# Second attention layer with query-major weights transposed by TensorE, first-layer attention weights loaded behind the inputs, a warm-up of 32 products and a new order of work

**Trace summary.** How to read it: one execution, slowest core, us unless ns; L and a number is a source line. 1 busy time by engine, 2 the same in 40 slices (tenths; PEclk the granted TensorE clock), 3 DMA queues, 4 the chain that set the end, 5 groups by cost and what they waited for, 6 DMA issues and landing times.

```text
span 136.5 us, 2737 instructions; the slowest of 8 cores (135.0 to 136.5 us)
## 1 busy us (share of the span) xinstructions
PE 120.6 (88%) x963; PEld 82.2 (60%) x963; DVE 98.7 (72%) x289; ACT 81.3 (60%) x150; POOL 43.6 (32%) x81
## 2 busy tenths in 40 slices
PE   7999999978999988578999899999989999998700
PEld 7937688854679884355487345445755667656500
DVE  0044159899699959896946866896789799987872
ACT  3036271490228994323996788987699789663430
POOL 7930000030004270349700043232200861715371
PEclk9999999999999999999999999999999999999995
DMA  3999810000000000000000000187000000010003
GB/s 83 216 296 297 272 73 0 0 0 2 0 5 0 0 2 0 0 5 0 0 7 0 0 2 2 43 235 192 2 0 5 0 0 5 0 38 19 0 2 98
DMA packets 4450, 6.50 MB, mean 48 GB/s; under 512 B 497, under 2 KB 3441, under 8 KB 4178
## 3 DMA queue, kind: packets, MB, share of 16 engines
q1 hardware_dynamic: 3874, 5.51, 14.4%
q10 hardware_dynamic: 416, 0.40, 1.4%
q0 software_dynamic: 144, 0.39, 1.0%
HBM read 4.20 MB, written 0.52 MB: 35 GB/s over the span
## 4 chain that ended last, share of the span: by engine, by line
PE 68%; ACT 12%; DVE 10%; POOL 4%; issue 3%; POOLq 0%; DVEq 0%; ACTq 0%
PE side L1772 8%; PE sc L1755 6%; PE sc L1734 5%; PE sc L1520 4%; PE sc L1599 4%; PE side L1619 4%; PE side L1534 3%; ACT probs L781 3%; PE side L1665 3%; PE sc L1619 3%; PE sc L1732 2%; PE sc L1749 2%; PE side L1582 2%; DVE low L1104 2%; ACT low L718 2%
## 5 line engine op out<-in xcount | busy, mean ns | idle before, releaser
L1296 DVE TENSOR_TENSOR probs<-sc,neg_heads 128x1024 f32<-128x1024 f32 x15 | 18.0, 1220 | 2.3 <-PE sc L1734 1.3
L781 ACT ACTIVATE probs<-sc 128x1024 f32<-128x1024 f32 x17 | 17.1, 1018 | 2.5 <-PE sc L1755 2.4
L781 ACT ACTIVATE probs<-probs 128x1024 f32<-128x1024 f32 x15 | 15.5, 1054 | 2.8 <-DVE probs L1296 2.7
L1772 PE MATMUL side<-probs,v 128*32 128x256 f32 x224 | 14.8, 385 | 0.0
L1734 PE MATMUL sc<-Qs,Ks 99*128 99x256 bf16 x64 | 11.8, 274 | 0.5 <-DVE probs L1296 0.4
L514 POOL TENSOR_TENSOR pos<-pos,neg 128x512 f32<-128x512 f32 x3 | 3.8, 1271 | 23.6 <-ACT neg L703 23.6
L1619 PE MATMUL side<-h,att 128*128 128x257 f32 x40 | 9.9, 382 | 0.0
L1772 PEld LDWEIGHTS side<-probs,v 128*32 128x32 f32 x224 | 5.9, 109 | 6.0 <-issue 2.7
L569 POOL TENSOR_SCALAR var<-mv 128x2 f32<-128x2 f32 (+2 forms) x10 | 2.3, 230 | 22.2 <-DVE mv L1230 22.2
L1755 PE MATMUL sc<-Qf,Kf 17*128 17x256 f32 x128 | 9.2, 400 | 0.2 <-ACT probs L781 0.2
L554 POOL TENSOR_TENSOR low<-low,neg_T 128x512 f32<-128x512 f32 x4 | 4.6, 1158 | 13.2 <-DVE low L1113 13.2
(11 more groups left out here) (261 smaller groups left out, 288.2 us busy)
## 6 DMA issues: line engine op xcount, KB each, us to landing
probs<-in_adj_cols_dram SPq DMA_DIRECT2D x1, 1024.0 KB, 9.3
probs<-in_adj_rows_dram SPq DMA_DIRECT2D x1, 1024.0 KB, 12.4
Qs<-att SPq DMA_DIRECT2D x5, 128.0 KB, 3.4
xT<-in_x_cols_dram SPq DMA_DIRECT2D x2, 256.0 KB, 5.1
x_nat<-in_x_dram SPq DMA_DIRECT2D x2, 256.0 KB, 12.1
Ks<-att SPq DMA_DIRECT2D x4, 128.0 KB, 3.2
Wqkv<-in_L_gnn_w_qkv_dram SPq DMA_DIRECT2D x1, 320.0 KB, 11.8
Wfc<-in_L_gnn_W_fc_dram ACTq DMA_DIRECT2D x1, 256.0 KB, 5.6
```

Of the source, the lines that this page charges most:

```text
L781: nc.scalar.activation(dst, src, ACT.Exp, scale=SCALE).then_inc(S["probs_ready"][s], 1)
L1296: nc.vector.tensor_tensor(kept, made, masks, ALU.add).then_inc(S["masked_ready"][s], 1)
L1772: last = nc.tensor.matmul(side(f"acc_{u}", s)[e * STRIP:(e + 1) * STRIP, 0:HN], v[s][:, j, g, e, :], probs[:, u % 2, e, j * HN:(j + 1) * H ...
```

**Old kernel.**

| what | value |
|---|---|
| device time, median of 3 runs | 139.04 us (138.66 to 139.27) |
| the profiled execution, device time | 138.35 us |
| its span, slowest core (all cores 135.0 to 136.5 us) | 136.5 us |
| TensorE matmul (PE) busy | 120.6 us, 88% |
| VectorE (DVE) busy | 98.7 us, 72% |
| ScalarE (ACT) busy | 81.3 us, 60% |
| GpSimd (POOL) busy | 43.6 us, 32% |
| chain that ended last, by engine | PE 68%, ACT 12%, DVE 10%, POOL 4% |
| granted TensorE clock, mean of a core | 0.980 to 0.986 |

**Task.**

```python
def _gat(inp, adj_mask, W, a):
    h = jnp.matmul(inp, W)
    F_ = h.shape[-1]
    f1 = jnp.matmul(h, a[:F_, 0])
    f2 = jnp.matmul(h, a[F_:, 0])
    e = jax.nn.leaky_relu(f1[:, :, None] + f2[:, None, :], ALPHA)
    if adj_mask is not None:
        e = jnp.where(adj_mask[None, :, :] > 0, e, NEG_INF)
    att = jax.nn.softmax(e, axis=2)
    return jax.nn.elu(jnp.einsum('bij,bjf->bif', att, h))

out = jax.nn.relu(jnp.matmul(x, mlp1_w) + mlp1_b); residual = out
out = jax.nn.elu(_gat(jax.nn.relu(out), None, W_fc, a_fc)) + residual
out = jax.nn.relu(jnp.matmul(out, mlp2_w) + mlp2_b); residual = out
out = jax.nn.elu(_gat(jax.nn.relu(out), adj, W_hand, a_hand)) + residual
x = _layernorm(x + jax.nn.relu(out))
...
# then x = _layernorm(x + L1(x)): masked attention of 8 heads, layer norm, feed-forward, layer norm
```

**Modification.** The second layer's weights are made query-major. VectorE's `neighbour_max` already leaves key term plus mask in `low`; ScalarE takes two exponentials of it with the row terms as biases (`exp_branches2`), VectorE takes the larger (`larger_branch2`), TensorE transposes the 16 tiles of 128x128 (`transpose_att2`), and VectorE and ScalarE copy two banks each back to SBUF (`keep_att2T`, `copy_att2T`) for `attend2`. The row terms, their transposes, the branch, the mask additions and the unmasking of empty rows go (the last to a branch of the head scores that is taken only when the scores are out of range); the row terms are four VectorE operations for both samples. The first layer's attention weights are loaded by the SyncE queue behind the transposed inputs and not by ScalarE's. `WARM_UP` falls from 46 to 32. The banks of PSUM and the order of steps on every engine are new.

```diff
+KEPT_BY_ACT = ((0, 1), (0, 3), (1, 1), (1, 3))
 INPUT_BY_PRODUCT = ((0, 2), (1, 0), (1, 1), (1, 2))
-WARM_UP = 46
+WARM_UP = 32
...
+        def att2T_kept(s, t):
+            on_act = (s, t) in KEPT_BY_ACT
+            kept = sum(((s, q) in KEPT_BY_ACT) == on_act for q in range(t + 1))
+            name = f"att2T_{int(on_act)}_kept"
+            return S[name][s], kept
...
+            def load_fc():
+                sp.dma_start(Wfc[:, :, 2:2 + H], W_fc.rearrange("(k p) n -> p k n", p=P)).then_inc(Wfc_loaded, 16)
...
             load_xT(0)
             load_rows()
             load_xT(1)
+            load_fc()
             load_adjacency()
             load_hand()
             load_weights()
...
-            def row_terms2(s):
-
-                step, done = S["s2_ready"][s], 6
-                pool.wait_ge(S["h2_copied"][s], count("h2_copied", s, 2))
-                pool.wait_ge(S["fmax2_ready"][s], count("fmax2_ready", s, T))
-                nc.gpsimd.tensor_tensor(s2[s][:, :], h2[s][:, :, 0], fmax2[s][:, :], ALU.add).then_inc(step, 1)
-                nc.gpsimd.tensor_scalar(f2s[s][:, :], h2[s][:, :, 1], ALPHA, None, ALU.mult
-                                        ).then_inc(S["f2s_ready"][s], 1)
-                pool.wait_ge(step, count("s2_ready", s, done, 1))
-                nc.gpsimd.tensor_scalar(m2[s][:, :], s2[s][:, :], 0.0, 1.0 - ALPHA, ALU.max, ALU.mult
-                                        ).then_inc(step, 1)
-                nc.gpsimd.tensor_scalar(row2[s][:, 1, :], h2[s][:, :, 0], ALPHA, None, ALU.mult).then_inc(step, 1)
-                nc.gpsimd.tensor_scalar(s2[s][:, :], s2[s][:, :], ALPHA, None, ALU.mult).then_inc(step, 1)
-                pool.wait_ge(step, count("s2_ready", s, done, 4))
-                nc.gpsimd.tensor_tensor(m2[s][:, :], m2[s][:, :], s2[s][:, :], ALU.add).then_inc(step, 1)
-                pool.wait_ge(step, count("s2_ready", s, done, 5))
-                nc.gpsimd.tensor_tensor(m2[s][:, :], m2[s][:, :], neg_empty[:, :], ALU.add).then_inc(step, 1)
-                pool.wait_ge(step, count("s2_ready", s, done, 6))
-                nc.gpsimd.tensor_tensor(row2[s][:, 0, :], h2[s][:, :, 0], m2[s][:, :], ALU.subtract
-                                        ).then_inc(S["row2_ready"][s], 1)
-                nc.gpsimd.tensor_tensor(row2[s][:, 1, :], row2[s][:, 1, :], m2[s][:, :], ALU.subtract
-                                        ).then_inc(S["row2_ready"][s], 1)
-
-            def mask_arguments2(s, j):
-                pool.wait_ge(S["arg2_ready"][s], count("arg2_ready", s, T, j + 1))
-                pool.wait_ge(masks_T_set, 1)
-                nc.gpsimd.tensor_tensor(low[s][:, j, :], low[s][:, j, :], neg_T[:, j, :], ALU.add
-                                        ).then_inc(S[f"argm2_{j // 2}_ready"][s], 1)
...
-                act.dma_start(Wfc[:, :, 2:2 + H], W_fc.rearrange("(k p) n -> p k n", p=P)).then_inc(Wfc_loaded, 16)
...
-            def low_branch2(s, j):
-                act.wait_ge(S["rows2_made"][s], count("rows2_made", s, 2, 1))
-                nc.scalar.activation(low[s][:, j, :], side("R2_rows", s), ACT.Identity,
-                                     bias=f2s[s][:, j:j + 1]).then_inc(S["low2_ready"][s], 1)
-
-            def exp_att2(s, j):
-                signal = f"argm2_{j // 2}_ready"
-                act.wait_ge(S[signal][s], count(signal, s, 2, j % 2 + 1))
-                nc.scalar.activation(att[s][:, j, :], low[s][:, j, :], ACT.Exp).then_inc(S["att2_ready"][s], 1)
+            def exp_branches2(s, t):
+                act.wait_ge(S["row2_ready"][s], count("row2_ready", s, 2))
+                nc.scalar.activation(att[s][:, t, :], low[s][:, t, :], ACT.Exp, bias=row2[s][:, 0, t:t + 1]
+                                     ).then_inc(S["branches2_ready"][s], 1)
+                nc.scalar.activation(low[s][:, t, :], low[s][:, t, :], ACT.Exp, bias=row2[s][:, 1, t:t + 1],
+                                     scale=ALPHA).then_inc(S["branches2_ready"][s], 1)
+
+            def copy_att2T(s, t):
+                act.wait_ge(S["att2T_made"][s], count("att2T_made", s, T, t + 1))
+                nc.scalar.copy(low[s][:, t, :], side(f"att2T_{t}", s)).then_inc(S["att2T_1_kept"][s], 1)

...
             load_first()
             relu_out1(0, 0)
-            load_tables()
             relu_out1(0, 1)
...
             relu_out2(0)
             copy_h2(0, 0)
             copy_h2(0, 1)
-            low_branch2(0, 0)
-            low_branch2(0, 1)
-            low_branch2(0, 2)
-            low_branch2(0, 3)
+            exp_branches2(0, 0)
+            exp_branches2(0, 1)
+            exp_branches2(0, 2)
             positive1(1, 0)
+            exp_branches2(0, 3)
             positive1(1, 1)
-            exp_att2(0, 0)
+            positive1(1, 2)
+            copy_att2T(0, 1)
             elu_twice1(1, 0, 0)
-            exp_att2(0, 1)
-            exp_att2(0, 2)
-            exp_att2(0, 3)
+            positive1(1, 3)
             elu_twice1(1, 0, 1)
-            positive1(1, 2)
-            positive1(1, 3)
+            copy_att2T(0, 3)
             elu_twice1(1, 1, 0)
...
-            def unmask_empty_rows():
-
-                dve.wait_ge(row_masks_made, 1)
-                dve.wait_ge(row_flags_set, ROW_FLAGS)
-                for t in range(T):
-                    nc.vector.tensor_scalar(neg_nat[:, t, :], neg_nat[:, t, :], occupied[:, t:t + 1], None,
-                                            ALU.mult).then_inc(masks_set, 1)
...
-                    dve.wait_ge(masks_set, T)
+                    dve.wait_ge(row_masks_made, 1)
...
-            def arguments2(s, j):
-
-                dve.wait_ge(S["rows2_made"][s], count("rows2_made", s, 2))
-                dve.wait_ge(S["low2_ready"][s], count("low2_ready", s, T, j + 1))
-                nc.vector.scalar_tensor_tensor(low[s][:, j, :], side("R1_rows", s), h2[s][:, j, 1:2],
-                                               low[s][:, j, :], ALU.add, ALU.max).then_inc(S["arg2_ready"][s], 1)
+            def larger_branch2(s, t):
+
+                dve.wait_ge(S["branches2_ready"][s], count("branches2_ready", s, 2 * T, 2 * t + 2))
+                nc.vector.tensor_tensor(att[s][:, t, :], att[s][:, t, :], low[s][:, t, :], ALU.max
+                                        ).then_inc(S["att2_ready"][s], 1)
+
+            def keep_att2T(s, t):
+                dve.wait_ge(S["att2T_made"][s], count("att2T_made", s, T, t + 1))
+                nc.vector.tensor_copy(low[s][:, t, :], side(f"att2T_{t}", s)).then_inc(S["att2T_0_kept"][s], 1)

...
             def row_terms2(s):

-                step, done = S["s2_ready"][s], 6
                 dve.wait_ge(S["h2_copied"][s], count("h2_copied", s, 2))
                 dve.wait_ge(S["fmax2_ready"][s], count("fmax2_ready", s, T))
-                nc.vector.tensor_tensor(s2[s][:, :], h2[s][:, :, 0], fmax2[s][:, :], ALU.add).then_inc(step, 1)
-                nc.vector.tensor_scalar(f2s[s][:, :], h2[s][:, :, 1], ALPHA, None, ALU.mult
-                                        ).then_inc(S["f2s_ready"][s], 1)
-                dve.wait_ge(step, count("s2_ready", s, done, 1))
-                nc.vector.tensor_scalar(m2[s][:, :], s2[s][:, :], 0.0, 1.0 - ALPHA, ALU.max, ALU.mult
-                                        ).then_inc(step, 1)
-                nc.vector.tensor_scalar(row2[s][:, 1, :], h2[s][:, :, 0], ALPHA, None, ALU.mult).then_inc(step, 1)
-                nc.vector.tensor_scalar(s2[s][:, :], s2[s][:, :], ALPHA, None, ALU.mult).then_inc(step, 1)
-                dve.wait_ge(step, count("s2_ready", s, done, 4))
-                nc.vector.tensor_tensor(m2[s][:, :], m2[s][:, :], s2[s][:, :], ALU.add).then_inc(step, 1)
-                dve.wait_ge(step, count("s2_ready", s, done, 5))
-                nc.vector.tensor_tensor(m2[s][:, :], m2[s][:, :], neg_empty[:, :], ALU.add).then_inc(step, 1)
-                dve.wait_ge(step, count("s2_ready", s, done, 6))
+                nc.vector.tensor_tensor(s2[s][:, :], h2[s][:, :, 0], fmax2[s][:, :], ALU.add
+                                        ).then_inc(S["s2_ready"][s], 1)
+                dve.wait_ge(S["s2_ready"][s], count("s2_ready", s, 2, 1))
+                nc.vector.scalar_tensor_tensor(m2[s][:, :], s2[s][:, :], ALPHA, s2[s][:, :], ALU.mult, ALU.max
+                                               ).then_inc(S["s2_ready"][s], 1)
+                dve.wait_ge(S["s2_ready"][s], count("s2_ready", s, 2, 2))
                 nc.vector.tensor_tensor(row2[s][:, 0, :], h2[s][:, :, 0], m2[s][:, :], ALU.subtract
                                         ).then_inc(S["row2_ready"][s], 1)
-                nc.vector.tensor_tensor(row2[s][:, 1, :], row2[s][:, 1, :], m2[s][:, :], ALU.subtract
-                                        ).then_inc(S["row2_ready"][s], 1)
-
-            def mask_arguments2(s, j):
-                dve.wait_ge(S["arg2_ready"][s], count("arg2_ready", s, T, j + 1))
-                dve.wait_ge(masks_T_set, 1)
```

(272 more changed lines are left out.)

135 lines of the change are left out of this document (43 added, 92 removed), and 33 rows, old and new, of the table BANK.

**Forecast.** TensorE was taken to set the pace until about 125 us. Start −1.2, second-layer idle time −2.3 and added transposes +1.8 sum to −1.7 us from 139.04, so 137.3 us, range 135.4 to 139.4.

**Outcome.** Change in run time: +4.5%.

The changed kernel takes 145.13 us (median of 6 runs) against 138.76 us: a ratio of 1.045, 95% interval 1.0418 to 1.0481. The profiled execution took 145.25 us with a span of 143.3 us on its slowest core, core 7; the other cores' spans are 137.2 to 142.8 us.

A forecast was written before the change was run, and what follows sets the result against it.

The forecast's parts named there:

- Start: TensorE's opening: fourteen fewer warm-up products save at most 1.5 us and the transposed input gets the queue to itself; counted −1.2 us.
- First-layer weights behind the inputs: At the start, 256 KB of weights moved behind the transposed input, within the −1.2 us; no cost for their later arrival counted.
- Second layer: From 50 to 65 us, no GpSimd row-term wait or mask additions: −2.3 of TensorE's 3.6 us idle; extra transposes counted separately.
- +1.8 us of transposes: Second layer on TensorE: 16 weight transposes per sample replace 8 of row terms, 16 more at 0.44 us for four.
- The new order: Order of steps on every engine: the forecast's sum has no term for it.
- The forecast's own way to the other side: Near 70 us, a longer exponential-to-copy chain delays sample 2's attention, idle time stays, transposes add: 140.2 us; slower given 0.17.

**Why the prediction was wrong.**

The forecast was 137.3 us, faster; the kernel took 145.13 us instead of 138.76. The main cause is the new order of work, which the forecast counted as nothing; at the start it acts together with the shorter warm-up. The new second layer adds little: between the first attention product and the first head product, where it lies, the slowest core lost 0.4 us. First, the late order: sample 0's last feed-forward part, with other late steps, was moved ahead of sample 1's last head products (the last products of probabilities and values). Put alone into the kernel before, this late order made it 141.53 us (+2.9); taken alone out of the changed kernel, it made that 142.06 us (-3.1). Second, the start: a warm-up of 32 followed directly by one-row products left TensorE at half speed until about 13 us on some cores. Two one-row products moved back by one step gave 1.6 us (142.06 to 140.50 us, with the late order undone). Some 1.8 us stay over the kernel before: the slowest core of that last kernel reaches its first attention product 1.8 us later, behind a half-speed stretch from 18.9 to 22.3 us, its attention layers take 0.4 us and its head products 0.9 us longer, and its tail is 0.5 us shorter.

- **Start, counted as -1.2 us for fewer warm-up products and an earlier input.** This step failed. The input did land 0.8 us sooner (4.3 instead of 5.1 us from its issue), but on the slowest core the first attention product came at 24.7 us instead of 20.8. The warm-up was priced as time on the engine alone. What it buys is the clock: the same pair of products took 2.08 us at 7.86 us and 1.02 us at 16.64 us on that core. With 46 warm-up products in the changed kernel no core had an early half-speed stretch and the time was 143.45 us (-1.7). The Trainium skill, TensorE: Matmul & The Clock Gate, What's actually happening, says that "the default state is throttled, and activity releases the throttle". The start of the traces agrees: the first 32 products took 0.11 us each, at half speed, and the clock rose behind them. With the first attention weights back on ScalarE's queue, the cores whose clock stayed up did gain: their first attention product came at 18.9 to 19.3 us, 19.7 to 20.8 before. In the old order the same start, with the weights moved as well, took 138.43 against 138.59 us; but one of its executions took 142.54 us, with two cores at half speed until 12.7 and 15.8 us, so the old order makes the late rise rare and does not exclude it.
- **First-layer weights behind the inputs, counted as harmless.** Right for the slowest core only: with the weights alone put back the changed kernel took 144.96 us. Six cores of the changed kernel wait 0.6 to 2.2 us for them; the two slowest, held at half speed until 13 us, do not.
- **Second layer, counted as -2.3 us of idle time and +1.8 us of transposes.** The idle time was mis-sized. From sample 1's hidden product to the first head product the slowest cores took 23.0 us before and 22.8 after; between the hidden products of sample 0 and sample 1 they took 19.7 and 20.2. Together, with the new early order in them, +0.3 instead of -0.5. The idle time shrank by 0.7 us, not 2.3: the GpSimd chain of 3.3 us went, but VectorE, busy 4.1 to 4.6 of every 5 us there, does the bound of the scores (1.32 and 0.34 us) between the two halves of the neighbour maxima, and TensorE waits for that. The transposes cost what was counted, 12 of them 1.46 us.
- **The new order, counted as nothing.** This is the step whose absence cost most. The head products of the changed kernel take 46.1 us instead of 44.2, even on a core whose clock stayed up to the last product; 1.27 us of that are the moved feed-forward products on the chain of waits (0.22 + 0.41 + 0.42 + 0.22). The tail that they left became 1.2 us shorter only where the clock held: with the late order alone in the kernel before, the stretch behind the last head product is 15.7 us on the one such core (17.0 before) and 18.1 us on the slowest (16.9 before). There the clock falls while feed-forward parts are still to come, and the same pair of products takes 0.80 instead of 0.49 us. This goes with the order: in the profiled executions the clock fell ahead of TensorE's last product on 30 of 40 cores with the new late order and on none of 32 with the old one.
- **The forecast's own way to the other side, 140.2 us,** saw a longer exponential, maximum, transpose and copy chain at 70 us; its last 0.6 us had no figure behind it. That stretch was not slower (22.8 against 23.0 us).

What stays open: why the clock falls early on some cores. On two cores of the changed kernel it fell at 10.7 and 11.4 us, 0.4 and 0.5 us behind a wait of 1.9 and 2.2 us for the first attention weights. The 18 falls that cores at full clock show between 16 and 21 us, all in the new early order, came between 0.1 us ahead of and 1.1 us behind the end of a stretch of six one-row products, itself behind a wait of 0.4 us; but the cores that kept their clock ran the same six, so the stretch is a suspect and not a shown cause. No run moved these six. The falls remain with the weights back on ScalarE's queue, with the late order undone and with the two earlier one-row products moved; with 46 warm-up products none of eight cores fell there, but with the old late order as well one of the four cores at full clock did. Open too are the 0.6 us of the 1.9 us in the head products that the moved products do not account for: the whole late order was exchanged, and not that feed-forward part by itself. Undoing the second layer by itself was not tried.

**What to carry to other kernels.**

Price a reordering by the stage that a product leaves and the stage that it enters, and by what it leaves of the clock: work moved out of the tail into a stretch where TensorE is the limit cost 1.9 us there here, gave back 1.2 us where the clock held, and lost another 1.2 us on the slowest core, where the emptier tail ran at half speed. Read a warm-up, and the products right behind it, by what the same products cost later in the trace, and look at every core: the slowest of eight sets the time, and one core of the changed kernel spanned 137.2 us while another took 143.3. A shorter warm-up that is harmless in most executions with one order need not be with another.

**What had not been expected of the hardware.**

Where two products that use one row of the array stand, ahead of or behind the first two full products, goes with how often a core's clock rises late. In the profiled executions with 32 warm-up products, 7 of 24 cores rose at 10 us or later with them ahead; with them behind none of 16 in the new order did, but 2 of 8 did in the kernel before, after waits of 0.87 and 0.70 us for their first weights. At the tail, a granted clock that fell at 132.6 us instead of behind the last product made the same pair of products 0.80 instead of 0.49 us. The fall came at different times on different cores of one execution, from 126.7 to 132.6 us, and on seven of the eight it came ahead of the last product.
